# Loading the first attention stacks in the projection stages, with rows of ones set once, a clearing copy over 128 rows and the causal triangle added by VectorE

## The chip, the cores and the metric

The kernel runs as one program on one core of one Trainium2 chip. The time is device microseconds of one execution. For the kernel before, three executions are shown with their median, and one further execution was profiled.

## The reference, cut to what matters

Eight images of 256 positions and 256 features pass a token layer, 77 text rows are appended, and the 8 x 333 rows of 256 features pass two blocks. Each block is a residual attention and a residual mixture of experts, each behind a layer norm without weights.

```python
h = h + L0_attn(layernorm(h))     # q, k, v by low rank maps; 16 heads of 16; softmax over 333 keys
h = h + L0_ffn(layernorm(h))      # 64 experts, top 6, and a shared branch
h = h + L1_attn(layernorm(h))     # as below
h = h + L1_ffn(layernorm(h))      # 8 experts, top 2, and a shared branch

scores = einsum('bhqd,bhkd->bhqk', q, k) * scale
scores = where(causal, -inf, scores)
attn = softmax(scores, axis=-1)
out = einsum('bhqk,bhkd->bhqd', attn, v)
return out @ wo + bo
```

## The kernel before, in words

The residual rows `h` stay in SBUF for the whole run, as 111 partitions by 24 tiles (three tiles of 111 rows for each of eight batch elements). The program is a sequence of seven stages, each a block in which the five engines run their own instruction lists and which ends when all have finished: the token layer (line 115), the first projection `holo_qkv` (562), the first attention `attention_beside` (682, not causal), the experts `experts0` (1697), the second projection `rotary_qkv` (1894), the second attention (682 again, causal) and the experts `experts1` (2085).

**Token layer.** SP, the engine whose queue issues nearly all copies, loads the inputs, and then for each image copies the result to `h` and writes a piece of an empty table (line 204). At the end it calls `clear_sums` (line 105): one copy of zeros from a blank tile of 111 partitions to the 2,664 rows of a sum in HBM (line 107), and three copies of 256 rows over 128 partitions (line 109). The stage's end waits for their issue, not for their landing; the first experts wait for the landing (`SUMS_CLEARED`). POOL's last work here is an addition for each image (line 441).

**Projections.** For each of the eight batch elements TensorE makes q and k, and ScalarE, VectorE and POOL split each into three bf16 parts (class `Splitter`, line 516: ScalarE's first part in line 532, VectorE's residue in 539, POOL's cast in 547, VectorE's subtraction in 553). Each of q and k has one buffer of parts. SP stores it to the tensor `split` in HBM (line 558), and ScalarE's first part of the next element waits for that store. In the second projection SP also loads two partial sums two elements ahead (line 1937); VectorE adds them (2028), takes the layer norm's statistics (469) and turns q and k by their positions (2042 to 2048). SP's lists are loops over the elements.

**Attention.** For 16 heads, q and k lie as stacks of bf16 parts, 96 rows in all, in the tiles `qst` and `kst`, in a ring of two batch elements, and three more rows carry the maxima in `qst` and ones in `kst`. One half of an element's stacks (8 heads) is loaded by 12 copies of 83.2 KB (`load_stacks`, 742 to 751). SP's list begins with the half (0, 0), the stage's weights (1089 or 1408), and the halves (0, 1), (1, 0) and (1, 1); each waits until the one before has landed. Behind them come, for each half, the rows of maxima: four copies to HBM (758) and one back (763). POOL's list begins with the ones rows of `kst` (793), and TensorE and VectorE wait for these and the small fills.

A batch element passes in four steps, each one iteration `it` behind the other, in slots of one head: scores (838), whose row maxima VectorE takes (970) and cuts into parts (979 to 987); the shifted scores, transposed (855), which ScalarE exponentiates (932); the products with the values (875) and their turning back (886), normalised by VectorE (997, 999); and beside these the side work of the class `OutputRouteShare0` or `OutputRouteShare1`: the output product, the layer norm, the routing and the shared expert branch of an element two or three behind, one slice for each head slot. The first iteration has only the scores, the second the scores and the shifted scores. A tile's scores of the next head wait until VectorE has reduced that tile (`s_max`).

In the causal attention the tile j of queries takes its scores over the first 111 (j + 1) keys, and a second product adds a triangle of -1e30 for the last 111 of them (line 842); the shifted scores have one of their own (859). The output's bias is a product with one row (line 1494) ahead of the two of the output weights (1496), and VectorE adds the result to `h` (1587).

## Time and profile before

| what | us |
|---|---|
| median of three executions | 2201.02 (2198.58 to 2204.53) |
| profiled execution, its time | 2212.89 |
| profiled execution, its span | 2211.1 |
| TensorE busy | 1785.7 (81% of the span) |
| VectorE busy | 896.2 (41%) |
| ScalarE busy | 598.5 (27%) |
| POOL busy | 572.6 (26%) |

The span is what the trace covers; the time of the same execution is 1.8 us longer, and this execution was 11.9 us slower than the median of the others. PE is TensorE's matrix product and PEld its weight load, DVE is VectorE, ACT ScalarE, POOL GpSimd, and SPq SyncE's queue, which issues copies. A `(xN)` counts instructions, "L838" is line 838. In a timeline the figures in brackets are the idle time ahead of the instruction and what ended it. Clock 1.00 is 2.4 GHz on TensorE, 0.50 is 1.2 GHz. The DMA share is the mean busy share of the 16 DMA engines.

### The profile page before, as it was taken

The numbers are of one execution on the slowest core, as the hardware profiler recorded it, in microseconds if no ns is written. First come the engines' busy times: TensorE is split into PE (matmuls) and PEld (weight loads), VectorE is DVE, ScalarE is ACT, GpSimd is POOL, SyncE is SP. The second block draws the span as 40 slices with busy tenths as digits, with TensorE's granted clock in tenths as the row PEclk, the third lists the DMA queues.
The fourth block names the chain that finished last, engine by engine and source line by source line (L and its number), as shares of the span: only waits on it lengthen the run. The fifth ranks groups of instructions, "written<-read, shape, count | busy, mean of one in ns | idle before, by whom it ended". The sixth has DMA issues, their size and how long they took to land. (4 is left out here: it accounts for less than half of the span.)

```text
span 2211.1 us, 38242 instructions
## 1 busy us (share of the span) xinstructions
PE 1785.7 (81%) x10643; PEld 1272.6 (58%) x10644; DVE 896.2 (41%) x2739; ACT 598.5 (27%) x1426; POOL 572.6 (26%) x504
## 2 busy tenths in 40 slices
PE   8917559989998537998485589999999858999997
PEld 6703224555554327887242466666666557888886
DVE  5505356776674312333474455445443210111111
ACT  1102215444445102222232143333334111111211
POOL 3202200444445543445112001111111111111211
PEclk9855558998898768999687589999999788999999
DMA  4333463444440008998364543322320056555654
GB/s 115 127 117 89 95 83 43 63 51 42 46 46 11 9 9 219 271 264 214 92 119 81 97 49 49 58 42 38 54 39 20 20 203 220 165 162 152 182 166 108
DMA packets 207341, 222.79 MB, mean 101 GB/s; under 512 B 58487, under 2 KB 181769, under 8 KB 198692
## 3 DMA queue, kind: packets, MB, share of 16 engines
q1 hardware_dynamic: 157204, 199.35, 37.6%
q0 software_dynamic: 50064, 22.52, 7.1%
q8 instruction: 38, 0.62, 0.1%
q14 instruction: 35, 0.29, 0.0%
HBM read 159.61 MB, written 78.57 MB: 108 GB/s over the span
## 5 line engine op out<-in xcount | busy, mean ns | idle before, releaser
L932 ACT ACTIVATE a_probs<-a_pt 111x333 f32<-111x333 f32 (+2 forms) x768 | 280.9, 401 | 453.7 <-PE a_pt L859 236.2
L970 DVE TENSOR_REDUCE a_nmax<-a_ps 111x1 f32<-111x333 f32 (+2 forms) x768 | 299.0, 440 | 234.5 <-PE a_ps L842 132.7
L855 PE MATMUL a_pt<-a_qst,a_kst 99*111 (+3 forms) x768 | 223.9, 336 | 51.1 <-DMA a_qst<-rowmax 29.4
L1117 POOL DMA_INDIRECT disp<-a_r_row_now,a_r_slots x144 | 195.6, 1358 | 236.9 <-ACT a_r_row_now L1236 158.0
L838 PE MATMUL a_ps<-a_kst,a_qst 96*111 (+3 forms) x768 | 211.7, 352 | 55.9 <-DMA a_kst<-split 52.6
L855 PEld LDWEIGHTS a_pt<-a_qst,a_kst 99*111 (+1 forms) x768 | 108.5, 145 | 203.8 <-issue 131.1
L2159 PE MATMUL e_ph<-e_xT,e_w 128*128 128x128 f32 x1568 | 188.5, 279 | 20.1 <-DMA e_w<-in_ew 19.0
L2159 PEld LDWEIGHTS e_ph<-e_xT,e_w 128*128 128x128 f32 x1568 | 181.2, 193 | 35.4 <-issue 30.8
L2171 PE MATMUL e_py<-e_w2s,e_g 128*128 x784 | 184.0, 389 | 0.0
L838 PEld LDWEIGHTS a_ps<-a_kst,a_qst 96*111 (+1 forms) x768 | 113.3, 150 | 108.1 <-POOL a_values L798 40.0
L2273 POOL DMA_INDIRECT out<-e_y,e_who x49 | 75.8, 1547 | 346.4 <-DVE e_y L2249 343.1
L875 PE MATMUL a_po<-a_probs,a_values 111*32 111x333 f32 (+2 forms) x1536 | 148.3, 462 | 16.6 <-DVE a_att L999 10.7
L2171 PEld LDWEIGHTS e_py<-e_w2s,e_g 128*128 128x128 f32 x784 | 148.9, 195 | 20.5
L2235 DVE COPY e_who<-e_x 128x1 uint32<-128x1 uint32 x49 | 7.5, 154 | 339.2 <-DMA out<-e_y,e_who 316.0
L2216 ACT ACTIVATE e_g<-e_ph 128x512 f32<-128x512 f32 x98 | 58.5, 597 | 314.0 <-PE e_ph L2159 314.0
L1887 POOL DMA_INDIRECT sum<-e_y,e_who x64 | 98.6, 1540 | 118.5 <-DMA sum<-e_y,e_who 93.6
L1772 PE MATMUL e_ph<-e_xT,e_w 128*88 128x128 f32 x1024 | 125.0, 276 | 0.0
L1446 POOL DMA_INDIRECT disp<-a_r_row_now,a_r_slots x48 | 66.5, 1386 | 219.3 <-issue 219.3
L1772 PEld LDWEIGHTS e_ph<-e_xT,e_w 128*88 128x88 f32 x1024 | 116.9, 159 | 0.7
L1537 PE MATMUL a_r_p<-a_r_sw,a_r_g 128*111 128x256 f32 x384 | 89.2, 383 | 0.6 <-DVE a_r_g L1632 0.6
L1476 PE MATMUL a_r_p<-a_r_xT,a_r_sw 128*128 128x333 f32 x256 | 89.6, 493 | 0.0
L842 PE MATMUL a_ps<-above,identb 111*111 111x111 bf16 x384 | 86.8, 237 | 0.0
(292 smaller groups left out, 2565.4 us busy)
## 6 DMA issues: line engine op xcount, KB each, us to landing
e_w<-in_ew SPq DMA_DIRECT2D x49, 1024.0 KB, 5.6
e_w<-in_w SPq DMA_DIRECT2D x64, 352.0 KB
a_qst<-split SPq DMA_DIRECT2D x192, 83.2 KB, 3.5
a_kst<-split SPq DMA_DIRECT2D x192, 83.2 KB, 4.7
e_w<-in_w SPq DMA_DIRECT2D x64, 176.0 KB
disp<-empty SPq DMA_DIRECT2D x8, 1284.0 KB, 8.3
e_x<-disp SPq DMA_DIRECT2D x64, 160.5 KB, 4.3
e_w2s<-in_ew SPq DMA_DIRECT2D x8, 1024.0 KB, 8.7
```

Of the source, the lines that this page charges most:

```text
L838: mm = nc.tensor.matmul(p_s[:, j, 0:w], qst[0:KROWS, ds(n % ring, 1), h, TP * j:TP * j + TP].rearrange("p a n -> p (a n)"), kst[0:KROWS, d ...
L855: mm = nc.tensor.matmul(p_t[:, bank, q0:S], kst[:, ds(n % ring, 1), h, TP * i:TP * i + TP].rearrange("p a n -> p (a n)"), qst[:, ds(n % ri ...
L875: mm = nc.tensor.matmul(p_o[VW * a:VW * a + VW, first_key(i):S], values[half][:, i, h % NHALF, :], probs[h % (2 * NGROUP)][:, i, first_key ...
L932: nc.scalar.activation(probs[h % (2 * NGROUP)][:, i, q0:S], p_t[:, (NT * h + i) % n_banks, q0:S], ACT.Exp).then_inc(exp_made, 1)
L970: nc.vector.tensor_reduce(nmax[:, j, h:h + 1], p_s[:, j, 0:w], AX_X, ALU.max, negate=True).then_inc(s_max, 1)
L1117: self.nc.gpsimd.indirect_dma_start(t.disp0, bass.IndirectOffsetOnAxis(ap=self.slots[:, j, k:k + 1], axis=0), self.row_now[:, j, :], None, ...
L1476: mm = self.nc.tensor.matmul(self.p[:, c % 2, 0:S], self.sw1[:, i, 128 * c:128 * c + 128], self.xT[:, i, :], start=(i == 0), stop=(i == 1))
L1537: mm = nc.tensor.matmul(self.p_three[:, j, :], self.g[:, c, TP * j:TP * j + TP], self.sw2[:, c, :], start=(c == 0), stop=(c == MC - 1))
L1772: mm = nc.tensor.matmul(p_h[w][u % 2][:, m, :], w13[u][:, c, I0 * w + IC * m:I0 * w + IC * m + IC], xT[u % 2][:, c, :], start=(c == 0), st ...
L1887: nc.gpsimd.indirect_dma_start(t.sum0[u % 2], bass.IndirectOffsetOnAxis(ap=who[u][:, 0:1], axis=0), y[u][:, :], None, bounds_check=T + PAD ...
L2159: mm = nc.tensor.matmul(p_h[m][:, k, :], w1[u][:, c, h0:h0 + 128], xT[u][:, c, :], start=(c == 0), stop=(c == 1))
L2171: mm = nc.tensor.matmul(p_y[u][:, 0:D], g[u][:, m, :], w2s[:, ds(e, 1), m, :].rearrange("p a n -> p (a n)"), start=(m == 0), stop=(m == MC ...
```

## The change

- The clearing copy is cut into one of 2,560 rows over 128 partitions, 20 rows each, and one of 104 rows over 104 partitions.
- The tiles `qst` and `kst` are allocated ahead of all stages and shared by both attentions. The ones rows of `kst` are set once, at the end of POOL's list in the token stage; the fills in the attentions go.
- The four stack halves of elements 0 and 1 are loaded in each projection stage, by SP, behind the stores of elements 2, 3, 5 and 6 (`store_and_load`); SP's loops over the elements are written out there.
- In the causal attention the scores of each tile are placed at the right end of their PSUM bank, so that the three diagonal blocks lie at the same columns. The triangle product of line 842 goes. VectorE waits for all three score products of a head, adds the triangle to the three diagonal blocks in one instruction, waits for it, and then takes the three maxima. POOL makes the triangle at the stage's start. The triangle of the shifted scores (line 859) stays.
- The product with the bias row (line 1494) goes. In the second projection POOL adds the bias to `h` for each element, when its normalised rows have been made.

```diff
-    sp.dma_start(t.sum0[1][0:T, :].rearrange("(g p) d -> p g d", p=TP), t.blank[0:TP, 0:D].unsqueeze(1).to_broadcast([TP, G, D])).then_inc(t.sem.cleared, 16)
+    whole = T // 128
+    sp.dma_start(t.sum0[1][0:128 * whole, :].rearrange("(p m) d -> p m d", p=128), t.blank[:, 0:D].unsqueeze(1).to_broadcast([128, whole, D])).then_inc(t.sem.cleared, 16)
+    sp.dma_start(t.sum0[1][128 * whole:T, :], t.blank[0:T - 128 * whole, 0:D]).then_inc(t.sem.cleared, 16)
...
-SUMS_CLEARED = 16 * 4
+SUMS_CLEARED = 16 * 5
...
+            pool.wait_ge(biased, B)
+            nc.gpsimd.memset(t.kst[MAXROW:MAXROW + NPART, :, :, :], 1.0).then_inc(stack_ones, 1)
+            pool.wait_ge(stack_ones, 1)
...
-            with sp.Fori(0, B) as n:
-                for c in cut:
-                    c.store(sp, n)
+            for n in range(B):
+                store_and_load(sp, t, cut, t.sem.stacks0, n)
...
-def attention_beside(nc, t, name, causal, side, new_sem, ctx):
+RING, HALVES, N_STACK = 2, NH // NHALF, 2 * NSLOT
+def load_stacks(sp, t, stack_loaded, n, half):
+    sp.wait_ge(stack_loaded, 16 * N_STACK * (HALVES * n + half))
+    heads = slice(NHALF * half, NHALF * half + NHALF)
+    for slots, which, dst in ((Q_SLOTS, 0, t.qst), (K_SLOTS, 1, t.kst)):
+        for r, part in enumerate(slots):
+            sp.dma_start(dst[HD * r:HD * r + HD, ds(n % RING, 1), heads, :].rearrange("d a h n -> d (a h) n"),
+                         t.split[ds(n, 1), which, part, HD * NHALF * half:HD * NHALF * (half + 1), :].rearrange("b (h d) n -> d (b h) n", d=HD)).then_inc(stack_loaded, 16)
+def store_and_load(sp, t, cut, stack_loaded, n):
+    for c in cut:
+        c.store(sp, n)
+    ahead = {2: (0, 0), 3: (0, 1), 5: (1, 0), 6: (1, 1)}
+    if n in ahead:
+        m, half = ahead[n]
+        for c in cut:
+            sp.wait_ge(c.stored, 16 * (m + 1))
+        load_stacks(sp, t, stack_loaded, m, half)
+def attention_beside(nc, t, name, causal, side, stack_loaded, new_sem, ctx):
...
-    stack_loaded, ones_set = sm("_stack_loaded"), sm("_ones_set")
-    s_made, s_max = sm("_s_made"), sm("_s_max")
+    ones_set = sm("_ones_set")
+    s_made, s_masked, s_max = sm("_s_made"), sm("_s_masked"), sm("_s_max")
...
-    ring, n_banks = 2, 2
-    halves, groups = NH // NHALF, NH // NGROUP
-    qst = sb("_qst", [KROWS + NPART, ring, NH, S], BF16)
-    kst = sb("_kst", [KROWS + NPART, ring, NH, S], BF16)
+    ring, n_banks = RING, 2
+    halves, groups = HALVES, NH // NGROUP
+    qst, kst = t.qst, t.kst
...
+    if causal:
+        after_set = sm("_after_set")
+        after = sb("_after", [TP, TP])
...
-    n_stack = 2 * NSLOT
+    n_stack = N_STACK
...
-            def load_stacks(n, half):
-                if not isinstance(n, int) or n >= ring:
-                    sp.wait_ge(t_made, NT * (NH * (n - ring) + NHALF * (half + 1)))
-                sp.wait_ge(stack_loaded, 16 * n_stack * (halves * n + half))
-                heads = slice(NHALF * half, NHALF * half + NHALF)
-                for slots, which, dst in ((Q_SLOTS, 0, qst), (K_SLOTS, 1, kst)):
-                    for r, part in enumerate(slots):
-                        sp.dma_start(dst[HD * r:HD * r + HD, ds(n % ring, 1), heads, :].rearrange("d a h n -> d (a h) n"),
-                                     t.split[ds(n, 1), which, part, HD * NHALF * half:HD * NHALF * (half + 1), :].rearrange("b (h d) n -> d (b h) n", d=HD)).then_inc(stack_loaded, 16)
+            def load_again(n, half):
+                sp.wait_ge(t_made, NT * (NH * (n - ring) + NHALF * (half + 1)))
+                load_stacks(sp, t, stack_loaded, n, half)
...
-                        load_stacks(it + 1, half)
-            load_stacks(0, 0)
+                        load_again(it + 1, half)
...
-            load_stacks(0, 1)
-            for half in range(halves):
-                load_stacks(1, half)
...
-            nc.gpsimd.memset(kst[MAXROW:MAXROW + NPART, :, :, :], 1.0).then_inc(ones_set, 1)
-            pool.wait_ge(ones_set, 1)
...
+            if causal:
+                nc.gpsimd.memset(after[:, :], 0.0).then_inc(after_set, 1)
+                pool.wait_ge(after_set, 1)
+                nc.gpsimd.affine_select(after[:, :], after[:, :], [[-1, TP]], ALU.is_ge, -1e30, base=0,
+                                        channel_multiplier=1).then_inc(after_set, 1)
...
-                pool.wait_ge(ones_set, 2 + half)
+                pool.wait_ge(ones_set, 1 + half)
...
-            pool.wait_ge(ones_set, 4)
+            pool.wait_ge(ones_set, 3)
...
-                    mm = nc.tensor.matmul(p_s[:, j, 0:w], qst[0:KROWS, ds(n % ring, 1), h, TP * j:TP * j + TP].rearrange("p a n -> p (a n)"),
-                                          kst[0:KROWS, ds(n % ring, 1), h, 0:w].rearrange("p a n -> p (a n)"),
-                                          start=True, stop=not causal, skip_group_check=causal)
-                    if causal:
-                        mm = nc.tensor.matmul(p_s[:, j, TP * j:w], t.identb[0:TP, 0:TP], t.above[:, 0, :],
-                                              start=False, stop=True, skip_group_check=True)
-                    mm.then_inc(s_made, 1)
+                    nc.tensor.matmul(p_s[:, j, 512 - w:512], qst[0:KROWS, ds(n % ring, 1), h, TP * j:TP * j + TP].rearrange("p a n -> p (a n)"),
+                                     kst[0:KROWS, ds(n % ring, 1), h, 0:w].rearrange("p a n -> p (a n)"),
+                                     start=True, stop=True).then_inc(s_made, 1)
...
+                if causal:
+                    dve.wait_ge(s_made, NT * (NH * n + h + 1))
+                    diagonal = p_s[:, :, 512 - TP:512]
+                    nc.vector.tensor_tensor(diagonal, diagonal, after[:, :].unsqueeze(1).to_broadcast([TP, NT, TP]), ALU.add).then_inc(s_masked, 1)
+                    dve.wait_ge(s_masked, NH * n + h + 1)
...
-                    dve.wait_ge(s_made, NT * (NH * n + h) + j + 1)
-                    nc.vector.tensor_reduce(nmax[:, j, h:h + 1], p_s[:, j, 0:w], AX_X, ALU.max, negate=True).then_inc(s_max, 1)
+                    if not causal:
+                        dve.wait_ge(s_made, NT * (NH * n + h) + j + 1)
+                    nc.vector.tensor_reduce(nmax[:, j, h:h + 1], p_s[:, j, 512 - w:512], AX_X, ALU.max, negate=True).then_inc(s_max, 1)
...
-            dve.wait_ge(ones_set, 4)
+            dve.wait_ge(ones_set, 3)
+            if causal:
+                dve.wait_ge(after_set, 2)
...
-                nc.tensor.matmul(self.p_three[:, j, :], self.one_row[:, :], t.bo[0:1, :], start=True, stop=False)
...
-                    mm = nc.tensor.matmul(self.p_three[:, j, :], self.xT[:, c, TP * j:TP * j + TP], t.wo[:, c, :], start=False, stop=(c == 1))
+                    mm = nc.tensor.matmul(self.p_three[:, j, :], self.xT[:, c, TP * j:TP * j + TP], t.wo[:, c, :], start=(c == 0), stop=(c == 1))
...
-                for c in cut:
-                    c.store(sp, n)
+                store_and_load(sp, t, cut, t.sem.stacks1, n)
...
-            with sp.Fori(0, B - 2) as n:
-                body(n, True)
-            body(B - 2, False)
-            body(B - 1, False)
+            for n in range(B):
+                body(n, n < B - 2)
...
+                pool.wait_ge(xf.xn_ready, n + 1)
+                settle(pool, t)
+                h = t.h[:, ds(NT * n, NT), :]
+                nc.gpsimd.tensor_tensor(h, h, t.bo[:, :].unsqueeze(1).to_broadcast([TP, NT, D]), ALU.add).then_inc(biased, 1)
+                pool.wait_ge(biased, n + 1)
...
+            t.qst = sb("qst", [KROWS + NPART, RING, NH, S], BF16, early)
+            t.kst = sb("kst", [KROWS + NPART, RING, NH, S], BF16, early)
...
-            phase(lambda ns, c: attention_beside(nc, t, "a0", False, OutputRouteShare0(io), ns, c))
+            phase(lambda ns, c: attention_beside(nc, t, "a0", False, OutputRouteShare0(io), t.sem.stacks0, ns, c))
...
-            phase(lambda ns, c: attention_beside(nc, t, "a1", True, OutputRouteShare1(io), ns, c))
+            phase(lambda ns, c: attention_beside(nc, t, "a1", True, OutputRouteShare1(io), t.sem.stacks1, ns, c))
```

## Rows read from the trace of the kernel before

**Rows 1.** Stretches: us, busy us by engine, then clock, DMA share, GB/s.

```profile
130.60:168.40 37.80, 0.00 (x0) 0.00 (x0) 0.02 (x1) 0.00 (x0) 0.00 (x0) 0.50 0.24 86
...
318.30:360.00 41.70, 37.95 (x205) 19.32 (x206) 26.04 (x68) 22.96 (x57) 0.51 (x1) 0.75 0.25 27
...
1290.00:1670.00 380.00, 353.88 (x2526) 246.85 (x2527) 188.89 (x666) 129.96 (x381) 54.38 (x54) 0.93 0.29 45
```

**Rows 2.** Timeline at the end of the token stage (start us, us, engine, line).

```profile
130.95 34.98 SPq L109 DMA_DIRECT2D sum<-blank  x1
...
168.38 1.08 DVE L469 BATCH_NORM_STATS2 hq_stats<-h 111x6 f32<-111x256 f32 x3 [48.08 <-PEq L181]
```

**Rows 3.** A stretch inside the clearing copy, columns as in rows 1.

```profile
135.00:140.00 5.00, 0.00 (x0) 0.00 (x0) 0.00 (x0) 0.00 (x0) 0.00 (x0) 0.50 0.20 72
```

**Rows 4.** DMA issues over the run (count, KB each, median us to landing).

```profile
disp<-empty SPq DMA_DIRECT2D x8, 1284.0 KB, 8.3
...
split<-hq_k_parts SPq DMA_DIRECT2D x8, 499.5 KB, 6.3
```

**Rows 5.** Timeline, the last work of POOL in the token stage.

```profile
121.49 1.26 POOL L441 TENSOR_TENSOR tok_image<-tok_scale,gb 128x512 f32<-128x512 f32 x1
```

**Rows 6.** Instructions of line 793 (ns min/median/max, first and last start).

```profile
L793 POOL MEMSET a_kst<- x2: 8972/8972/8972, 268.6 to 1206.5; 3x10656 bf16 x2
```

**Rows 7.** Timeline of PE at the start of the first attention.

```profile
279.50 9.95 PE L838 MATMUL a_ps<-a_kst,a_qst 96*111 96x333 bf16 x24 [19.48 <-DMA a_kst<-split]
...
318.35 0.78 PE L855 MATMUL a_pt<-a_qst,a_kst 99*111 99x333 bf16 x2 [15.17 <-DMA a_qst<-rowmax]
```

**Rows 8.** Group of the last instruction of the cut of the maxima (busy us, mean ns).

```profile
L987 DVE STREAM_TRANSPOSE a_mturned<-a_mparts 128x96 bf16<-128x96 bf16 x32 | 8.9, 278 | 1.1
```

**Rows 9.** Stretches with one pair of stores and with one load of a stack half.

```profile
196.70:202.00 5.30, 4.68 (x13) 2.08 (x12) 1.98 (x8) 0.83 (x2) 1.10 (x2) 0.50 0.83 191
...
294.50:303.00 8.50, 8.50 (x21) 3.46 (x21) 8.50 (x22) 0.00 (x0) 0.00 (x0) 0.50 1.08 112
```

**Rows 10.** Instructions of lines 558 and 532, columns as in rows 6.

```profile
L558 SPq DMA_DIRECT2D split<-hq_q_parts x8: 372/372/407, 184.8 to 261.1; - x8
...
L558 SPq DMA_DIRECT2D split<-hq_k_parts x8: 372/372/372, 185.6 to 261.9; - x8
...
L532 ACT ACTIVATE hq_k_parts<-hq_pk x8: 720/720/727, 181.3 to 257.6; 128x666 bf16<-128x666 f32 x8
```

**Rows 11.** Stores of the second projection stage (columns as in rows 6).

```profile
L558 SPq DMA_DIRECT2D split<-p_p_q_parts x8: 372/406/433, 1091.5 to 1199.0; - x8
```

**Rows 12.** Timeline, VectorE's split of q and of k in the first projection stage.

```profile
183.33 1.30 DVE L553 TENSOR_TENSOR hq_q_parts<-hq_q_rest,hq_q_parts 128x666 bf16<-128x666 f32 x1 [0.33 <-POOL hq_q_parts L547]
184.56 0.84 DVE L553 TENSOR_TENSOR hq_k_parts<-hq_k_rest,hq_k_parts 128x666 bf16<-128x666 f32 x1
```

**Rows 13.** Timeline of PE, the output product of one tile.

```profile
1437.41 0.68 PE L1494 MATMUL a_r_p<-bo,a_r_one_row 1*111 1x256 f32 x2
...
1438.02 1.12 PE L1496 MATMUL a_r_p<-wo,a_r_xT 128*111 128x256 f32 x4
```

**Rows 14.** Timeline, start of the second attention.

```profile
1219.48 0.98 DVE L970 TENSOR_REDUCE a_nmax<-a_ps 111x1 f32<-111x333 f32 x3 [0.18 <-PE a_ps L842]
...
1254.81 0.50 PE L855 MATMUL a_pt<-a_qst,a_kst 99*111 99x333 bf16 x1 [14.25 <-DMA a_qst<-rowmax]
```

**Rows 15.** Group of a TensorTensor with a PSUM operand (busy us, mean ns).

```profile
L1292 DVE TENSOR_TENSOR a_r_g<-a_r_g,a_r_p 128x333 f32<-128x333 f32 (+1 forms) x15 | 7.5, 501 | 0.5
```

**Rows 16.** Timeline of PE, one head's scores in the steady second attention.

```profile
1462.58 0.22 PE L842 MATMUL a_ps<-above,identb 111*111 111x111 bf16 x1
...
1462.71 0.30 PE L838 MATMUL a_ps<-a_kst,a_qst 96*111 x1
...
1463.11 0.21 PE L842 MATMUL a_ps<-above,identb 111*111 111x111 bf16 x1
...
1463.16 2.47 PE L1476 MATMUL a_r_p<-a_r_xT,a_r_sw 128*128 128x333 f32 x8
```

More of the change, by code:

```diff
@@ L1378, in begin @@
         self.before32, self.before = tile("before32", [TP, TP]), tile("before", [TP, TP], BF16)
[L1379 removed]
+        self.ones = tile("ones", [TP, 128], BF16)
         self.stats, self.mv = tile("stats", [TP, NT, 6]), tile("mv", [TP, NT, 2])
```

10 lines of the change are left out of this document (6 added, 4 removed).

## The prediction

> **What bounds the kernel now.** I read the table by stretch first, then the timeline at each border between stages, because no single engine bounds the whole run. Two sorts of stretch matter. The first sort is idle time at borders. From 130.6 to 168.4 us no compute engine works, and the DMA engines are 24% busy [rows 1]. VectorE's first instruction of the next stage had waited 48.08 us [rows 2]. The second sort is the steady part of the second attention, 1290 to 1670 us: TensorE is busy for 353.88 of 380 us, VectorE for 189 and ScalarE for 130 [rows 1]. There a TensorE instruction removed is worth its spacing, while VectorE has room. The expert stages are not touched.
>
> **The clearing copy.** The token stage ends with SP's copies. The big one (line 107) is followed at 130.95 by one that holds SP for 34.98 us [rows 2]. Meanwhile the DMA share is 0.20 at 72 GB/s [rows 3]: 0.20 of 16 engines is about three, and 111 rows are 3 times 37. So three engines move it at 24 GB/s each. Over 128 rows, sixteen would give 384 GB/s, or 7 us for 2,560 rows of 1 KB instead of 35. The other limit is the rate of `disp<-empty`, 1284 KB in 8.3 us [rows 4]: 17 us. The next stage now starts 37.4 us after that second issue [rows 2]. If SP waits for the copy to drain and then spends some 1.5 us on the small ones, it starts after about 8.5: **-29**. Ends: -35 (no wait at all, a few issues under 1 us each) and -19 (17 us of draining). The extra copy of 104 rows is one more issue of 0.3 us and hides behind this. The fill of the ones rows takes POOL 8.97 us [rows 6], and POOL's last token work ends at 122.75 [rows 5]. It would end near 131.8, before SP's copies are through, so it costs nothing; without that cover it would cost at most 1 to 2 us.
>
> **The stack loads and the first attention's start.** TensorE's first score starts at 279.50, having waited for the load of the first stack half [rows 7]; the stage starts at 268.6, with the fill on POOL [rows 6]. With the stacks present POOL is left with small fills, at most the 1.9 us between the big fill's end at 277.6 and that score; I take 1.4, so the scores start near 270.0. One half of a batch takes 9.95 us [rows 7], and VectorE's cut of the maxima some 1.3 us (an estimate: five instructions, none longer than the last, 0.28 us [rows 8]). So both halves, two cuts and 0.5 us of preparation end near 293.6. Now the first shifted score starts at 318.35, because SP issues two more stack loads before the rows of maxima [rows 7]. That is **-24.7**; ends -20 (a load of weights or a landing I missed) and -26.
>
> The loads do not vanish: they move into the projection stages, onto the queue that carries the split stores. A pair of stores keeps the DMA engines busy for 5.3 us, one load for 8.5 [rows 9], together 13.8; a batch lasts (261.1 - 184.8) / 7 = 10.9 [rows 10]. I take SP's copies, all in one queue, to be served in order; the next batch's stores then start about 2.9 us late. Does this matter? The k store is issued 0.8 us after the q store [rows 10] and lands 6.3 us later [rows 4], 7.1 after the pair's start, and ScalarE refills that buffer for the next batch 181.3 + 10.9 - 184.8 = 7.4 after it [rows 10]. Only 0.3 us are spare, so some 2.6 us reach the chain, after each of four loads (after batches 2, 3, 5 and 6; the last delays the stage's end): **+10**. Ends: 0 (the engines share more kindly) and +20 (each load costs near five). Unrolling SP's loop costs nothing, since SP only waits between the stores. The Trainium skill's page "DMA: Bandwidth & Descriptors", section "Queues, rings and completion order", says that each DMA engine consumes one issuer's descriptors in ring order; by that rule the term stays at +10, and if a later copy could overtake it would be near 0.
>
> The second projection has (1199.0 - 1091.5) / 7 = 15.4 us a batch [rows 11], but also loads of the sums. Stores, a load and the sums ask for about 17 us, and twice (batches 3 and 4) the sums come some 2 us late; the later loads meet no sums. **+4**, ends 0 and +10.
>
> **The bias moved to POOL** is one addition over 111x768 a batch, by the 1.26 us of the 512-element one [rows 5] about 1.9 us. POOL is idle there. But VectorE's split of q, beside POOL's cast, took 1.30 us against 0.84 for k [rows 12]. The new addition lies beside that same subtraction, so up to 0.5 us by the row, twice in eight visible behind TensorE's own wait: **+1**, ends 0 and +8. The Trainium skill's page "SBUF — State Buffer", section "Who interferes with whom", says that a VectorE instruction with two SBUF inputs waits fully for a POOL instruction that reads SBUF; by that rule the term would be near the +8 end, since the subtraction would wait out about 1 us each time.
>
> In the second attention the bias product goes. It starts at 1437.41 and its successor at 1438.02 [rows 13]: 0.61 us, three times a batch, 1.8. Six of the eight batches lie in the steady part, two behind it: **-3.6** for these two (ends 0, -4).
>
> **The second attention's start.** Now the stage starts at 1206.5 [rows 6] and the first shifted score at 1254.81 [rows 14]. POOL's fills, with the new triangle, take 2 us, so scores can start at 1208.6. But the mask makes the first batch slower. VectorE needs an addition over 111x333 in PSUM, 0.50 us by its kind [rows 15], then three reductions in 0.98, and the third score (0.5 at this clock) [rows 14] can only start when the third reduction of the head before is done. That cycle is 0.50 + 1.0 + 0.55 + about 0.2 of signals = 2.25 us a head, 36 for sixteen. With the cuts the first shifted score starts near 1248.8: **-6**, ends -2 and -10. The second batch, at the slow clock, becomes bound by that cycle: **+1**, ends 0 and +5.
>
> **The steady part.** From one mask product to the product behind it there are 0.13 and 0.05 us in the head shown [rows 16], 0.09 on average, three times a head: 0.27, or 4.3 us for 16 heads. With the bias 6.1 a batch. Against it stands the addition: VectorE ends each head's maxima some 0.8 us later relative to the scores, and where TensorE waits for VectorE's side work behind it (the normalised rows, the placing, the outputs' normalisation), that shows. I take 2 us a batch. 4.1 times six: **-24.6**. Ends: -37 (nothing shows) and +14 (the 0.53 us of addition and wait shows in all 96 heads, 51 against 37).
>
> **Sum:** -29 -24.7 +10 +4 +1 -3.6 -6 +1 -24.6 = -71.9. The profiled execution took 2212.89 us (span 2211.1, 1.8 around it), and would take 2141. The median shown, 2201.02, lies 11.9 below it, so the forecast is 2201.0 - 71.9 = **2129 us**.
>
> **The rivals.**
> - *Loads and mask hide.* Queue delays of 3 instead of 14, nothing of the mask visible in the steady part (-37): 23 better, 2106. For it: VectorE is half idle. Against: 0.3 us of slack in the stores. Chance 0.22.
> - *The queue takes it back.* Both stages at their ends, +30 instead of +14: 2145. For it: 13.8 us of transfers in 10.93. Chance 0.13.
> - *The mask shows in every head.* The steady part at +14, the start at -2, the second batch at +5: 46 worse, 2175. Against: one head is 4 us of TensorE work, the mask path 2.25. Chance 0.10.
> - *POOL's addition holds VectorE.* The addition starts before VectorE's subtraction for q, which then waits out about 1 us in each batch of the second projection: 7 more, 2136. For it: the 1.30 us in rows 12. Against: TensorE's own wait behind it covers part. Chance 0.05. The rule of the Trainium skill's page "SBUF — State Buffer", cited above, would give this time.
> - *The clear isn't faster.* If the rows' count does not set the number of engines, 72 GB/s stays and the 29 us go: 2158. Against: the share of 0.20. Chance 0.05.
> - *TensorE's clock falls* (slower than before). The steady part is granted 0.93 of full speed, the first attention's stretch 318 to 360 only 0.75 [rows 1]. If the waits for VectorE open gaps so that the level of 1.2 GHz is granted as often here, the remaining 355 us become 355 x 0.93 / 0.75 = 440, 85 more: 2214. It decides from a granted mean of 0.76 down. Chance 0.03. The Trainium skill's page "TensorE: Matmul & The Clock Gate", section "Why this matters for your kernels", advises against idle gaps between bursts of matmuls for this very reason; by its rule a mask product on TensorE is worth more than its spacing, and 2214 is what the rule would give.
>
> **How the numbers follow.** The forecast has 0.42. The range, 2090 to 2162, takes in the first two rivals and the clear's; it leaves out the mask in every head and the clock, and a little below. From no change a measurement tells about 0.3%, 6.6 us. All cases but the last lie faster, though a part of the second last might shrink: faster 0.96, same 0.01, slower 0.03.
>
> **What would show it.** The stage after the token layer starts near 140 instead of 168 us, with a DMA share near full before it. The stores of batches 3, 4, 6 and 7 in the first projection stage land some 3 us late, and its length grows from 100 to 110 us. No wait for `a_kst<-split` is left at either attention's start, and the first shifted scores come 25 us and 42 us behind the stages' starts. In the second attention the time of a batch falls by some 4 us, and new waits of TensorE for VectorE appear. A border still at 35 us, a projection stage of equal length, or an unchanged batch time would each prove its own term wrong.

## The result and the profile after

The changed kernel takes 2128.76 us (median of four runs, 2113.64 to 2137.64) against 2199.82 for the kernel before: a ratio of 0.9666, with a 95% interval of 0.9599 to 0.9733. In a second measurement (after_again below, six runs, median 2127.64) the ratio was 0.9632 (0.9598 to 0.9666). The forecast was 2129. In ratios the forecast was 0.967; that lies inside the first interval and just above the second. The number fits better than its terms do, and in part by luck: the clearing copy and the first attention's start came out as forecast, the queue's price was far too large, the bias's gain too small, and the mask's price too small by two thirds. One run among all of those below, 2120.69 us of mask_none, fell into a slower state and is left out of its median.

**The border behind the token stage.** The timeline of SP and VectorE of the changed kernel (start, duration, engine, line):

```profile
129.24 0.63 SPq L108 DMA_DIRECT2D sum<-blank  x1
129.92 4.54 SPq L109 DMA_DIRECT2D sum<-blank  x1
134.50 2.57 SPq L111 DMA_DIRECT2D sum<-blank  x2
137.51 1.02 SPq L111 DMA_DIRECT2D out<-blank  x1
...
139.09 1.08 DVE L475 BATCH_NORM_STATS2 hq_stats<-h 111x6 f32<-111x256 f32 x3 [20.66 <-PEq L184]
```

The copy that held SP for 34.98 us [rows 2] is gone, and the next stage starts at 139.09 instead of 168.38: 29.3 us earlier. Of these, 27.9 are the copies' (from the first one's issue to the next stage's start 9.85 us instead of 37.76, and 9.8 in each of the nine traces with this copy); the other 1.4 were won ahead of them, by scatter. A stretch inside the copies (us, busy us of the five engines, clock, DMA share, GB/s) answers to rows 3:

```profile
130.00:136.00 6.00, 0.00 (x0) 0.00 (x0) 0.00 (x0) 0.00 (x0) 0.00 (x0) 0.50 0.95 324
```

The DMA share is 0.95 and not 0.20, and 324 GB/s flow instead of 72.

**The first projection.** The last q store starts 93.8 us behind the stage's first work, against 92.7 before. Two stretches, from the third pair of stores to the fourth and from there to the fifth, each with a pair of stores and a load of a half (us, busy us of the five engines, clock, DMA share, GB/s):

```profile
177.20:187.70 10.50, 9.48 (x24) 4.63 (x24) 5.68 (x14) 3.16 (x6) 2.65 (x4) 0.50 1.06 169
187.70:199.80 12.10, 10.03 (x25) 5.12 (x26) 5.68 (x13) 3.71 (x7) 3.01 (x5) 0.50 1.19 183
```

A batch has 10.5 and 12.1 us here, not the 13.8 to which the forecast had added 5.3 and 8.5 [rows 9]. ScalarE's first part of the split shows what is left of the queueing (idle us before it, times):

```profile
  PE hq_pq L611: 22.0, 8
  DMA split<-hq_k_parts: 4.4, 4
```

The first line is ScalarE's ordinary wait for TensorE's q; by the second the buffer of k is late in four of the eight batches, by 4.4 us in all.

**The two starts of attention.** TensorE's first scores, and its first shifted score, in the first attention (timeline):

```profile
242.01 11.21 PE L863 MATMUL a_ps<-kst,qst 96*111 96x333 bf16 x27 [9.03 <-POOL a_values L823]
...
265.50 0.78 PE L876 MATMUL a_pt<-qst,kst 99*111 99x333 bf16 x2 [2.34 <-DVE a_r_last_slot L1273]
```

No load is waited for here any more [rows 7]. From the last q store to the first shifted score there are 32.6 us instead of 57.2, 24.7 less. In the second attention it looks otherwise (all engines' timeline, cut to VectorE and TensorE):

```profile
1144.82 1.23 PE L863 MATMUL a_ps<-kst,qst 96*111 96x111 bf16 x3 [1.02 <-DVE a_nmax L997]
...
1146.09 0.51 DVE L991 TENSOR_TENSOR a_ps<-a_ps,a_after 111x333 f32<-111x333 f32 x1 [0.62 <-PE a_ps L863]
1146.63 0.98 DVE L997 TENSOR_REDUCE a_nmax<-a_ps 111x1 f32<-111x111 f32 x3
1146.96 0.46 PEld L863 LDWEIGHTS a_ps<-kst,qst 96*111 96x111 bf16 x2 [1.27 <-DVE a_nmax L997]
```

The cycle of a head is 1146.96 - 1144.82 = 2.14 us (2.25 forecast): three scores, then the addition, then the maxima, and none beside another. From the last q store to the first shifted score there are 46.0 us against 55.8: 9.8 less, where the first attention gained 24.7.

**The steady part.** Five batches of the second attention, between the same rows of maxima, before and after:

```profile
1353.20:1678.80 325.60, 306.14 (x2151) 212.89 (x2151) 159.31 (x561) 109.81 (x320) 52.26 (x51) 0.94 0.28 46
```

```profile
1275.70:1599.20 323.50, 305.20 (x1904) 207.52 (x1902) 196.45 (x641) 110.06 (x322) 53.83 (x52) 0.88 0.28 47
```

TensorE has 247 instructions fewer, and gained 2 us. VectorE has the 37 us of additions. TensorE is idle for 18.3 us instead of 19.5. Its waits in the changed kernel's stretch (total us, times, longest):

```profile
PE a_pt L876 <- ACT a_probs L953: 6.5, 25, 0.5
PE a_po L896 <- DVE a_att L1026: 5.5, 5, 1.1
PE a_po L907 <- ACT a_oT L961: 2.3, 10, 0.3
PE a_r_p L1531 <- DVE a_r_rows L1634: 1.8, 5, 0.4
```

No wait for the maxima or the addition is among them, so no new wait ate the gain. What differs is the granted clock: 0.88 instead of 0.94. A mean of 0.88 over the levels 2.4 and 1.2 GHz is 24% of the time at the lower, against 12%. By this estimate the lower level takes 323.5 x 0.12 = 39 us from the stretch against 325.6 x 0.06 = 20.

Against the forecast's terms (last q stores, first shifted scores and the experts' first loads bound the stretches):

| stretch | forecast | traces |
|---|---|---|
| clearing copy | -29 | -29.3 |
| first projection | +10 | +1.1 |
| first attention's start | -24.7 | -24.7 |
| second projection | +5 | -0.7 |
| second attention's start | -6 | -9.8 |
| second attention behind it | -27.2 | -13.3 |
| stretches that the change doesn't touch | 0 | -22.6 |
| sum | -71.9 | -99.3 |

The last line but one is scatter. The profiled execution of before was 13.1 us above the median of its four runs, the one of after 15.1 below its own. The experts at the end took, from their first load to their last, 386.6 us in the first and 375.0 in the second, and between 377 and 385 in the twelve traces below, whatever they contained; the first attention behind its start took between 501 and 519 in these. The token stage too ended anywhere between 137 and 150 us in the nine traces with the changed kernel's copy, since its last work ahead of the copies was over sooner or later. So the stretches are compared below, beside the ratios.

### The profile page after: what moved, and what is told of

It reads as the page before. It is cut to its first block and busy times, and to the rows that moved or that the text cites. A ratio compares the mean times of both kernels' runs of the same rounds, so it can differ in the third digit from the quotient of the medians.

```text
span 2111.8 us, 37224 instructions
## 1 busy us (share of the span) xinstructions
PE 1763.2 (83%) x10211; PEld 1247.6 (59%) x10212; DVE 957.8 (45%) x2867; ACT 597.9 (28%) x1426; POOL 580.0 (27%) x512
## 5 line engine op out<-in xcount | busy, mean ns | idle before, releaser
L997 DVE TENSOR_REDUCE a_nmax<-a_ps 111x1 f32<-111x333 f32 (+2 forms) x768 | 293.4, 439 | 84.9 <-PE a_ps L863 76.0
L863 PE MATMUL a_ps<-kst,qst 96*111 (+3 forms) x768 | 215.7, 358 | 40.8 <-POOL a_values L823 19.6
L876 PE MATMUL a_pt<-qst,kst 99*111 (+3 forms) x768 | 225.4, 337 | 25.1 <-ACT a_probs L953 16.4
L876 PEld LDWEIGHTS a_pt<-qst,kst 99*111 (+1 forms) x768 | 109.0, 145 | 178.8 <-issue 105.7
L2190 PE MATMUL e_ph<-e_xT,e_w 128*128 128x128 f32 x1568 | 187.8, 279 | 13.4 <-DMA e_w<-in_ew 12.7
L863 PEld LDWEIGHTS a_ps<-kst,qst 96*111 (+1 forms) x768 | 108.5, 148 | 110.5 <-DVE a_nmax L997 41.6
L991 DVE TENSOR_TENSOR a_ps<-a_ps,a_after 111x333 f32<-111x333 f32 x128 | 65.4, 511 | 106.9 <-PE a_ps L863 106.1
L1505 PE MATMUL a_r_p<-a_r_xT,a_r_sw 128*128 128x333 f32 x256 | 94.8, 516 | 0.0
```

Of the source, the lines that this page charges most:

```text
L863: nc.tensor.matmul(p_s[:, j, 512 - w:512], qst[0:KROWS, ds(n % ring, 1), h, TP * j:TP * j + TP].rearrange("p a n -> p (a n)"), kst[0:KROWS ...
L876: mm = nc.tensor.matmul(p_t[:, bank, q0:S], kst[:, ds(n % ring, 1), h, TP * i:TP * i + TP].rearrange("p a n -> p (a n)"), qst[:, ds(n % ri ...
L997: nc.vector.tensor_reduce(nmax[:, j, h:h + 1], p_s[:, j, 512 - w:512], AX_X, ALU.max, negate=True).then_inc(s_max, 1)
L1505: mm = self.nc.tensor.matmul(self.p[:, c % 2, 0:S], self.sw1[:, i, 128 * c:128 * c + 128], self.xT[:, i, :], start=(i == 0), stop=(i == 1))
L2190: mm = nc.tensor.matmul(p_h[m][:, k, :], w1[u][:, c, h0:h0 + 128], xT[u][:, c, :], start=(c == 0), stop=(c == 1))
```

## The experiments

**One part at a time.** stacks_only, bias_only and mask_only are the kernel before with the lines of that part of the diff above. clear_125 is the changed kernel with another shape of the clearing copy:

```diff
-    whole = T // 128
-    sp.dma_start(t.sum0[1][0:128 * whole, :].rearrange("(p m) d -> p m d", p=128), t.blank[:, 0:D].unsqueeze(1).to_broadcast([128, whole, D])).then_inc(t.sem.cleared, 16)
-    sp.dma_start(t.sum0[1][128 * whole:T, :], t.blank[0:T - 128 * whole, 0:D]).then_inc(t.sem.cleared, 16)
+    rows = 125
+    whole = T // rows
+    sp.dma_start(t.sum0[1][0:rows * whole, :].rearrange("(p m) d -> p m d", p=rows), t.blank[0:rows, 0:D].unsqueeze(1).to_broadcast([rows, whole, D])).then_inc(t.sem.cleared, 16)
+    sp.dma_start(t.sum0[1][rows * whole:T, :], t.blank[0:T - rows * whole, 0:D]).then_inc(t.sem.cleared, 16)
```

> The changed kernel with the clearing copy over 125 partitions and 21 rows each, and the remaining 39 rows in a second copy. Theory of the forecast (the number of DMA engines is the largest number up to 16 that divides the rows of the copy's first dimension: 5 for 125, against 16 for 128 and 3 for 111): the copy moves at 5 times 24 GB/s and holds the stage's end for some 15 to 20 us longer than the 8 us of the changed kernel. Rival (more partitions are simply faster, or the longer runs per partition are): within 1 us of the changed kernel.

Its ratio to the kernel before is 0.9707 (0.9662 to 0.9753). SP's timeline, and a stretch inside the copy:

```profile
132.84 19.16 SPq L110 DMA_DIRECT2D sum<-blank  x1
```

```profile
135.00:150.00 15.00, 0.00 (x0) 0.00 (x0) 0.00 (x0) 0.00 (x0) 0.00 (x0) 0.50 0.34 120
```

Three partitions fewer cost 14.6 us more on SP (19.16 against 4.54), and 13.6 up to the next stage's start (23.4 behind the first copy's issue, against 9.85; expected were 15 to 20), at 120 GB/s and a share of 0.34, about five of sixteen engines. That there are nearly as many partitions doesn't help; what counts is by how many engines they divide. The Trainium skill's page "DMA: Bandwidth & Descriptors", section "Why a DMA increments its semaphore by 16 and not by 1", takes the largest number of engines up to 16 that divides the slowest dimension of both sides of the copy; by that rule it is 3, 5 and 16 for 111, 125 and 128, and the shares of 0.20, 0.34 and 0.95 agree.

stacks_only:

> The kernel before with the stack loads in the projection stages and the rows of ones set once. From the traces so far: each of the two attention starts 24.7 us shorter, projection stages at most 1 us longer each: 48 us in all, ratio 0.978. By the forecast's terms for the queue it would be 14 us less, ratio 0.984.

The ratio is 0.9801 (0.9751 to 0.9851), 45 us. Its first attention starts 25.0 us sooner behind the last q store (32.2 against 57.2), its second 24.5 (31.3 against 55.8). The first projection grew by 2.4 us (95.1), the second by none. In the ten other traces with the loads, the first projection took between 92.1 and 94.8 us, against 92.7 in each of the three without them. The queue's term was between 0 and 2.4, not 10.

bias_only:

> The kernel before, with the bias added by POOL in the second projection and TensorE's bias product gone. The product was priced at 1.8 us a batch. If that is right, the second attention is 14.6 us shorter and the second projection at most 1 us longer: ratio 0.993. If the product was hidden (TensorE only waits elsewhere), under 5 us: ratio 0.998 or above. If POOL's addition holds VectorE's subtraction, the second projection grows by 7 us and more.

The ratio is 0.9888 (0.9842 to 0.9934): some 25 us, with an interval of 10 either way. The five steady batches (VectorE's rows of maxima bound them as above):

```profile
1336.90:1647.90 311.00, 290.98 (x2121) 206.97 (x2120) 159.14 (x561) 109.56 (x320) 52.19 (x50) 0.95 0.28 48
```

325.6 - 311.0 = 14.6 us in five batches are 2.9 a batch, where the forecast had 1.8. The clock was 0.95 against 0.94, and 0.01 of it is 3 us of such a stretch. stacks_only and mask_back (below) differ there in the bias product alone, both at 0.93, by 326.3 - 314.2 = 12.1 us: 2.4 a batch. The second projection took 106.8 us from its first to its last q store, against 107.5: the addition on POOL shows nowhere. It does hold VectorE (changed kernel, timeline):

```profile
1024.70 1.81 POOL L2105 TENSOR_TENSOR h<-h,bo 111x768 f32 x1
1025.64 1.57 DVE L559 TENSOR_TENSOR p_p_q_parts<-p_p_q_rest,p_p_q_parts 128x666 bf16<-128x666 f32 x1
```

The subtraction takes 1.57 us instead of 0.84, and ends 0.70 after POOL's end at 1026.51. Where it starts only 0.35 ahead of POOL's end, it takes 1.06, and ends 0.71 after it. The Trainium skill's page "SBUF — State Buffer", section "Who interferes with whom", has the shared port as an exclusive lock; by that rule the subtraction waits for POOL's end, and the trace agrees. The wait lies off the path all the same.

mask_only:

> The kernel before, with the triangle added by VectorE and nothing else of the change. In the changed kernel the addition cost 14.8 us ahead of the first shifted score and 3.7 us behind it (against mask_back). Here the first rows of maxima wait for the stack loads anyway: if that wait covers the addition, the first part costs 0 to 4 us and the whole is 4 to 8 us slower than the kernel before (ratio 1.002 to 1.004); if it doesn't, 18 us (1.008). The forecast's term for the steady part, 24.6 us gained, would make it 0.99.

The ratio is 1.0036 (1.0015 to 1.0056): this part alone makes the kernel slower, by 8 us. Its start is only 1.2 us longer (57.0 against 55.8), since the loads cover the cycle of the heads; the rest of the second attention takes 554.3 us against 541.6, 12.7 more. The forecast's -24.6 holds the bias too; its part for the mask was 2 - 4.3 us a batch, -14 in six, and has the wrong sign. Two stretches of five steady batches, of this kernel and, for the comparison above, of stacks_only:

```profile
1346.50:1682.20 335.70, 315.52 (x1935) 209.66 (x1934) 196.05 (x641) 110.37 (x323) 54.08 (x52) 0.89 0.27 45
```

```profile
1299.90:1626.20 326.30, 307.59 (x2152) 214.47 (x2152) 160.03 (x562) 109.55 (x320) 52.25 (x51) 0.93 0.27 46
```

The exchange made the stretch 10.1 us longer than before (335.7 against 325.6), at a clock of 0.89 instead of 0.94. By the estimate used above the lower level takes 335.7 x 0.11 = 37 us here against 20, more than the whole loss.

**Product and addition, each with and without the other.** The changed kernel has the addition and no product; mask_back has the product alone, with the scores at the left end of their bank and each tile's maximum behind that tile's own product, as in the kernel before (cut to the main lines):

```diff
+                    if causal:
+                        mm = nc.tensor.matmul(p_s[:, j, TP * j:w], t.identb[0:TP, 0:TP], t.above[:, 0, :],
+                                              start=False, stop=True, skip_group_check=True)
+                    mm.then_inc(s_made, 1)
...
-                    nc.vector.tensor_tensor(diagonal, diagonal, after[:, :].unsqueeze(1).to_broadcast([TP, NT, TP]), ALU.add).then_inc(s_masked, 1)
```

> The changed kernel, but the triangle is again TensorE's product on the scores, and VectorE's addition is gone. Theory A (the removed products give their spacing, some 0.27 us a head, but TensorE is granted the lower clock more often and takes much of it back): the second attention, from the first shifted score to the experts' first load, takes some 536 us against 528 in the changed kernel's trace, at a granted mean of 0.92 where the changed kernel had 0.88 in its steady part; the whole is 8 to 15 us slower than the changed kernel. Theory B (VectorE's addition is on the path and eats the saving): as fast as the changed kernel or faster, at the same clock.

mask_none is the changed kernel less its addition, but with the wait for all three products of a head that stands ahead of it; it leaves out the causal mask of the maxima and weakens that of the shifted scores, so that it doesn't compute the reference and serves for its time alone. mask_both is the changed kernel with the plus lines, at the right end of the bank:

> The changed kernel without VectorE's addition and without TensorE's product in the scores, so that the row maxima are taken over unmasked keys; the triangle of the shifted scores is made of -1 instead of -1e30, to keep the sums above zero. The causal mask is thus left out. Theory A: the first batch's cycle of 2.15 us a head falls to 1.6, 8 us at the start of the second attention, and the steady part changes by under 5 us, since nothing there waits for the addition. Theory B: the steady part gets 15 us or more shorter as well, for the addition and its wait, 0.5 us in 96 heads, were on the path.

> The changed kernel with TensorE's triangle product on the scores kept beside VectorE's addition (the triangle is added twice). Theory A: the products cost their spacing again, some 34 us of TensorE's time in eight batches at full clock, and the granted clock rises to 0.93, so that about half is given back: 15 us slower than the changed kernel. Theory B: the cost is that of the products alone, the clock stays near 0.88, and it is some 30 us slower. Theory C (the lower clock in the changed kernel's trace is chance): the same 30 us, with clocks that scatter from run to run without regard to the product.

> The changed kernel, unchanged, for a second trace. Theory A and B: the steady part of the second attention is granted 0.88 again, and its second-half rows of maxima come some 64.7 us apart. Theory C: the clock there is another one, up to 0.94, and the batches are then 61 us apart. The experts at the end, which no part of the change touches, took 375 us here and 387 in the kernel before: if that is chance, this run shows another value between.

Medians of six runs each on one chip (five for mask_none), in us:

| | no addition | addition |
|---|---|---|
| no product | 2097.17 (mask_none) | 2127.64 (after_again) |
| product | 2109.54 (mask_back) | 2136.25 (mask_both) |

The addition costs 30 us without the product and 27 with it; the product costs 12 and 9. The 12 is too small: mask_none waits for all three products ahead of its maxima and mask_back doesn't, so that mask_none's start is 6.7 us longer (37.9 against 31.2). So the exchange of one for the other loses 18 us, and mask_back, at a ratio of 0.954 (0.9508 to 0.9573), is faster than the changed kernel at 0.9632. Theory A had expected 8 to 15 us the other way. Theory B has the order right, but not the equal clock. Of the 18 us, 14.7 lie ahead of the first shifted score (31.2 us from the last q store, against 45.9), the rest behind it. VectorE at that start in the second trace of mask_back (timeline):

```profile
1146.62 0.98 DVE L987 TENSOR_REDUCE a_nmax<-a_ps 111x1 f32<-111x333 f32 x3 [0.18 <-PE a_ps L859]
1147.83 0.98 DVE L987 TENSOR_REDUCE a_nmax<-a_ps 111x1 f32<-111x333 f32 x3 [0.23 <-PE a_ps L859]
```

A head takes 1.21 us there and not 2.14: the maxima of one tile lie beside the scores of the next, and the products are covered. The five steady batches of mask_back, mask_none and mask_both:

```profile
1275.20:1589.40 314.20, 295.11 (x2122) 210.62 (x2122) 159.66 (x562) 109.54 (x320) 52.19 (x50) 0.93 0.29 47
```

```profile
1261.00:1567.10 306.10, 288.85 (x1887) 197.26 (x1886) 156.66 (x562) 109.56 (x320) 52.21 (x50) 0.92 0.29 49
```

```profile
1303.60:1630.30 326.70, 309.71 (x2128) 220.57 (x2127) 196.71 (x641) 109.54 (x320) 53.15 (x51) 0.89 0.28 46
```

Without the product the stretch is 8.1 us shorter, 1.6 a batch (mask_back and mask_none), and with the addition beside it 3.2, 0.6 a batch (mask_both and the changed kernel), not the 4.3 of the forecast. The clock follows the addition, not the product: 0.93 and 0.92 without it, 0.89 and 0.88 (the second trace of the changed kernel has 0.88 again) with it. Theory C, chance, falls with that. Between mask_none and the changed kernel there are 17.4 us; by the same estimate the lower clock takes 323.5 x 0.12 - 306.1 x 0.08 = 14 of them.

**What it is of the addition.** Three kernels take VectorE's time, the lateness of the maxima and the use of PSUM apart. idle_addition is mask_back with an addition that nobody reads, behind the maxima (the wait for it is cut here):

```diff
                     nc.vector.tensor_reduce(nmax[:, j, h:h + 1], p_s[:, j, 0:w], AX_X, ALU.max, negate=True).then_inc(s_max, 1)
+                if causal:
+                    nc.vector.tensor_tensor(unused[:, :, :], unused[:, :, :], unused[:, :, :], ALU.add).then_inc(s_unused, 1)
```

> The kernel with the triangle back on TensorE (mask_back), but VectorE does an addition over 111x333 in SBUF, on a tile that nobody reads, behind the three maxima of each head of the second attention. It says what of the addition's price is VectorE's time as such and what is that the maxima come later. Theory D (the late maxima are the price: the scores of the next head and the lower clock follow from them): the start of the second attention costs at most 3 us more than mask_back's 31.2 us from the last q store to the first shifted score, hardly more than the addition itself on the cycle of a head, and the steady part keeps a granted clock of 0.93 and 314 us; the ratio to the kernel before stays within 0.5% of mask_back's 0.954. Theory E (VectorE's time is the price): the clock falls to 0.88 and the steady part takes 323 us or more, the ratio is 0.960 or above.

idle_ahead has the same addition ahead of the maxima, behind a wait for all three products of the head:

> The triangle on TensorE as in mask_back, and the addition that nobody reads, over 111x333 in SBUF, now ahead of the three maxima of each head and behind a wait for all three products: VectorE's work is that of idle_addition, the order and the lateness of the maxima are those of the changed kernel, but nothing is read or written in PSUM. Theory F (the lateness lowers the granted clock): 0.88 in the steady part, as in the changed kernel, and five batches there take 324 us or more; from the last q store to the first shifted score 45 to 48 us. Theory G (the addition's reading and writing of PSUM does it): 0.93 and some 320 us, as in idle_addition.

The ratios are 0.9602 (0.9567 to 0.9636) and 0.9714 (0.9675 to 0.9753). The stretches of five batches, idle_addition first:

```profile
1272.00:1591.70 319.70, 297.33 (x2119) 212.09 (x2118) 191.74 (x640) 109.54 (x320) 52.98 (x50) 0.93 0.28 47
```

```profile
1291.30:1617.20 325.90, 307.53 (x2127) 218.92 (x2126) 196.03 (x641) 109.81 (x320) 54.69 (x51) 0.90 0.27 46
```

The same work of VectorE costs 5.5 us in the stretch behind the maxima (319.7 against mask_back's 314.2, of it 3.3 in TensorE's waits: 22.4 us idle against 19.1), at the same clock, and 11.7 ahead of them, at a lower one. (mask_back's second trace has 311.2, so each of these may be 3 us more.) From the last q store to the first shifted score it is 34.5 us against 46.9. So neither theory D nor E holds alone: VectorE's time has a price of about half a per cent of the kernel (0.9602 against 0.954 and 0.9557 for mask_back's two measurements; the intervals overlap), and its place ahead of the maxima another 1.1%, clear of the intervals. Theory G, that PSUM is the reason, falls for the main part: the idle addition touches only SBUF, and the clock falls to 0.90 with it, if not quite to the 0.88 and 0.89 of the kernels that add in PSUM.

tile_by_tile is the changed kernel with the addition cut in three, one for each tile (cut to the new lines):

```diff
                     dve.wait_ge(s_made, NT * (NH * n + h) + j + 1)
+                    if causal:
+                        diagonal = p_s[:, j, 512 - TP:512]
+                        nc.vector.tensor_tensor(diagonal, diagonal, after[:, :], ALU.add).then_inc(s_masked, 1)
+                        dve.wait_ge(s_masked, NT * (NH * n + h) + j + 1)
                     nc.vector.tensor_reduce(nmax[:, j, h:h + 1], p_s[:, j, 512 - w:512], AX_X, ALU.max, negate=True).then_inc(s_max, 1)
```

> The changed kernel, but VectorE adds the triangle to each tile's diagonal block by itself and takes that tile's maxima right behind, so that the first tile's buffer is free again much earlier; VectorE has two more instructions a head. If lateness is the price (theory F), the first tile's scores come sooner: the part from the last q store to the first shifted score is 36 to 42 us against 46, and the steady clock lies between 0.88 and 0.93; the whole may equal mask_back. If the addition as such is the price, the two further instructions make it 5 to 10 us slower than the changed kernel.

```profile
1287.00:1631.20 344.20, 313.08 (x1899) 211.52 (x1898) 220.77 (x794) 110.22 (x322) 52.92 (x51) 0.86 0.26 44
```

The start did get shorter, to 42.2 us from 46. But the steady part takes 344.2 us, with 31 us of TensorE idle, and the ratio is 0.9758 (0.9708 to 0.9808), worse than the changed kernel. The hope that it might equal mask_back was wrong: two more instructions and two more waits a head cost more than the earlier first tile gives. The clock, 0.86, went below both bounds of the expectation, though the first tile's maxima come earlier: so it isn't the lateness of the first tile that the clock follows.

mask_back once more, on the chip of idle_ahead, tile_by_tile and stacks_only:

> The changed kernel with the triangle on TensorE, for a second look beside the other kernels of this chip: some 0.955 of the kernel before, a clock of 0.93 in the steady part, 31 us from the last q store to the first shifted score, and thus 16 to 20 us ahead of the changed kernel. Its token stage, which took 9 us longer in the last trace than in the changed kernel's, is expected to scatter without a cause in the edit.

Its ratio is 0.9557 (0.9515 to 0.9598), its median 2106.79 us, its steady clock 0.95, and its first shifted score comes 31.3 us behind the last q store. It is the fastest kernel of this study that computes the reference, 18 us ahead of the changed kernel by the table above, and 17 by its ratio here.

## Why the prediction was right, and where it wasn't

**The clearing copy** was forecast at -29. It gave 27.9, and the stage ended 29.3 earlier; the count of engines behind it is shown by clear_125.

**The starts of the attentions** were forecast at -24.7 and measured so in the first. (The terms named there add up to 293.0, not 293.6: 23.0 us from the first score to the first shifted one; the sum used 23.6, and 23.5 were measured.) In the second the forecast of the cycle, 2.25 us a head, was measured as 2.14, 1.8 us in sixteen heads; the forecast's own terms, 1208.6, 36 and two cuts of 1.3, add up to 1247.2 where it wrote 1248.8. The start gained 9.8 instead of 6. By the experiments that is 24.5 won by the loads, less 14.7 lost to the mask.

**The queue.** +10 and +4 were sized by adding the engines' time for a pair of stores and for a load. Together they took 10.5 to 12.1 us, not 13.8, and the k part that waits for its buffer (4.4 us in four waits) passes on only 1.1 us. The mechanism is there; the first stage's term of 10 is at least four times too large (0 to 2.4), and the second stage's 4 was nothing (107.4 against 107.5 in stacks_only). By the forecast's own sign, a projection stage of nearly equal length proves the term wrong.

**The steady part** is the step that failed, by two terms: the product's price of 4.3 us a batch and the addition's of 2. The forecast took the product's price from the distance between its start and the next one's, 0.09 us, three times a head. But in the trace a head's three scores with their products hold TensorE for a median of 0.68 us until the next instruction, and for 0.63 without them (medians of the 71 and 64 heads at full clock in the stretches of five batches, of the kernel before and of mask_none). One such head of mask_none (timeline of PE):

```profile
1422.32 0.79 PE L863 MATMUL a_ps<-kst,qst 96*111 x3
1422.95 1.32 PE L1502 MATMUL a_r_p<-a_r_xT,a_r_sw 128*128 128x333 f32 x4
```

That is 0.05 a head, not 0.27: the scores themselves take up most of the distances when the products are gone. Against this gain of 0.6 to 1.6 us a batch stands the addition, forecast at 2 and measured at 3.5 (17.4 us in five batches). It came by the way of the sixth rival, at a smaller size: the clock's mean fell to 0.88, not to 0.76. That it falls when an addition stands ahead of the maxima is shown; why isn't, since TensorE's waits in sum are no longer than before, and the new waits that the forecast expected didn't appear. The bias, 1.8 forecast, gave 2.4 to 2.9.

**The sum.** Sorted by parts, the forecast was -29 for the clear, -35 for the loads (two starts of 24.7, less 14 for the queue), -14 for the bias, +6 for the mask (+19 at the start, -13 behind it) and +1 for POOL's addition: -72. The experiments gave -28, -45, -25 and +18: -80, near what the second measurement shows (0.9632 of 2212, -81), where the first showed -71. This sum is a loose one, for the loads and the bias have intervals of some 10 us either way, and the clearing copy has no ratio of its own. The mask's 12 us too little stood against the loads' 10 and the bias's 11 too much caution: that the forecast of the whole came so close is luck.

## What to carry to other kernels

Before an operation is moved from a busy engine to an idle one, ask what waits for its result. Here products that filled some 0.05 us of TensorE's time a head were exchanged for an addition that nothing else could cover, between the scores and the release of their buffer. And a stage that looks free of new waits in the profile may still be slower: read the granted clock of the same stretch beside its length. A transfer that is moved beside another should be priced by a stretch that holds both.

## What was not expected of the hardware

The stretches of five batches of all fourteen traces sort by one property. Where no addition stands between the scores and VectorE's maxima, the granted mean is 0.92 to 0.95 (seven traces); where one stands ahead of them, it is 0.86 to 0.90 (seven), although TensorE's longest wait in the changed kernel's stretch is 1.1 us, as in the kernel before. Three of them are not shown above, the second traces of mask_back and of the changed kernel, and clear_125. In the first group mask_none, which has the wait for all three products but no addition, is the lowest with 0.92.

```profile
1261.60:1572.80 311.20, 291.23 (x2122) 207.55 (x2121) 159.41 (x561) 109.53 (x320) 52.23 (x51) 0.95 0.29 48
```

```profile
1277.20:1601.40 324.20, 305.84 (x1907) 208.02 (x1906) 196.29 (x641) 110.92 (x324) 54.56 (x52) 0.88 0.28 47
```

```profile
1301.60:1626.60 325.00, 306.51 (x1902) 208.03 (x1901) 196.12 (x640) 110.38 (x322) 53.83 (x52) 0.87 0.27 46
```

The lower level isn't spread over the stretch. TensorE waits once in each batch for some 1.1 us, for VectorE's normalised outputs (`a_att`). In the changed kernel the lower level is granted once a batch, from within 2.3 us of that wait's end, and holds for 14 to 20 us. A batch's wait, and the stretches ahead of it, behind it and up to the next (TensorE is busy for 82%, 97% and 94% of them):

```profile
1297.56 0.82 PE L896 MATMUL a_po<-a_probs,a_values 111*32 111x333 f32 x8 [1.10 <-DVE a_att L1026]
```

```profile
1290.00:1297.56 7.56, 6.20 (x44) 4.18 (x42) 5.60 (x18) 2.94 (x9) 0.43 (x2) 1.00 0.00 0
1298.10:1311.70 13.60, 13.13 (x69) 8.93 (x65) 7.46 (x25) 3.45 (x10) 0.65 (x2) 0.50 0.27 44
1311.80:1361.00 49.20, 46.19 (x304) 31.49 (x304) 31.50 (x105) 18.36 (x55) 9.20 (x9) 1.00 0.32 53
```

The same wait stands in each batch of the kernel before, but there the lower level comes in shorter pieces, of 7 us at most, and not always at the wait. The longest is as long as this one:

```profile
1378.70:1385.50 6.80, 6.56 (x44) 4.36 (x45) 5.07 (x18) 1.32 (x5) 0.89 (x1) 0.50 0.02 2
```

Over the five batches the lower level holds for 31 to 48 us in the seven traces without an addition ahead of the maxima, and for 68 to 99 in the seven with one. The Trainium skill's page "TensorE: Matmul & The Clock Gate", section "Why this matters for your kernels", advises against idle gaps between bursts of matmuls. The changed kernel has the same 1.1 us as its longest gap, and no more idle time than the kernel before (18.3 us against 19.5), yet twice the time at the lower level, a quarter of the stretch. So by the length of the gaps alone the two kernels would have been granted the same; what in the pattern of short waits brings it about stays open.
